# Reordered digits, a fourth low-digit row on GpSimd, roots refined from a quotient, and norms applied upper half first

### What is the reference?

```python
def _layernorm(x, axis=-1, eps=1e-05):
    m = jnp.mean(x, axis=axis, keepdims=True)
    v = jnp.var(x, axis=axis, keepdims=True)
    return (x - m) / jnp.sqrt(v + eps)

def _L0_gnn_ref(x, weight, bias, gumbel):       # x: (64, 128, 1024)
    N, B, T = (1024, 16, 128)
    xp = jnp.transpose(x, (2, 0, 1))
    n = xp.shape[0]
    x_avg = xp.mean(axis=1)
    x_norm = x_avg / jnp.maximum(jnp.linalg.norm(x_avg, axis=-1, keepdims=True), 1e-12)
    sim = (x_norm @ x_norm.T + 1.0) * 0.5
    sim_flat = sim.reshape(-1)
    score0 = sim_flat + gumbel[:, 0]
    score1 = 1.0 - sim_flat + gumbel[:, 1]
    adj = (score0 > score1).astype(xp.dtype).reshape(n, n)
    adj_sym = jnp.clip(adj + adj.T, 0.0, 1.0)
    nmask = jnp.clip(adj_sym + jnp.eye(n, dtype=xp.dtype), 0.0, 1.0)
    common = nmask @ nmask.T
    max_common = common.max()
    valid = adj_sym * (common > 1.0).astype(xp.dtype) > 0
    struct = jnp.where(valid, common / max_common * common, 0.0)
    W = adj * struct
    deg = W.sum(axis=0)
    dinv = jnp.where(deg > 0, deg ** (-0.5), 0.0)
    Wn = dinv[:, None] * W * dinv[None, :]
    xw = jnp.einsum('nbt,to->nbo', xp, weight)
    out = jnp.einsum('sd,sbt->dbt', Wn, xw) + bias
    return jnp.transpose(out, (1, 2, 0))

h = jnp.maximum(_layernorm(x, axis=-1), 0.0)
x = x + _L0_gnn_ref(h, adj, L0_gnn_bias, L0_gnn_gumbel)
```

### What does the change do?

- The layer norm's small chain: instead of a halved root, its reciprocal and one more reciprocal, it takes the reciprocal of (variance + eps) while ScalarE takes the root, multiplies the two, and refines that quotient by one Newton step. A stage follows each of the first six statistics instructions of a group, where the second was skipped.
- The same for both roots of the node factors. The sums of squares are made 64 columns wide instead of 1.
- The turning of the diagonals moves from behind the replication to ahead of the sums of squares, and two of five filler matmuls go.
- Replication, norm and the cosines of block row 7 go upper half first.
- Low digits of row 3 move from VectorE to GpSimd.
- VectorE makes the high digits of row 4 between the first batch's pieces instead of ahead of the second root.
- Batch 3's digits come ahead of batch 2's first sum.

```diff
 
     ACT_HIGH = (5, 6)
-    POOL_LOW = (0, 1, 2)
+    POOL_LOW = (0, 1, 2, 3)
     VECTOR_HIGH = tuple(i for i in range(C) if i not in ACT_HIGH)
...
-            act.wait_ge(s_guard, 1)
-            act.activation(node[:, 1, :], ps[:, COLUMN_BANK, 64:72], ACT.Sqrt).then_inc(s_root, 1)
-
             for k, upper in enumerate((True, False)):
                 act.wait_ge(s_d_turned, k + 1)
                 act.activation(diagonal_slots(upper, 1), by_chunk(ps[:, TURN_BANK + k, :]), ACT.Copy).then_inc(s_d_kept, 1)
+            act.wait_ge(s_guard, 1)
+            act.activation(node[:, 1, :], node[:, 7, :], ACT.Sqrt).then_inc(s_root, 1)
...
+            def guard(t):
+                _, _, guarded, _, _, _, _, var = rows(t)
+                dve.wait_ge(s_mv, t + 1)
+                dve.tensor_scalar(guarded, var, EPS, None, ALU.add).then_inc(s_guarded, 1)
+
             def invert(t):
-                half_, _, _, inv, *_ = rows(t)
+                _, _, guarded, inv, _, _, _, _ = rows(t)
+                dve.wait_ge(s_guarded, t + 1)
+                dve.reciprocal(inv, guarded).then_inc(s_inv, 1)
+
+            def quotient(t):
+                std_, _, _, inv, quot, _, _, _ = rows(t)
                 dve.wait_ge(s_std, t + 1)
-                dve.reciprocal(inv, half_).then_inc(s_inv, 1)
-
-            def quotient(t):
-                _, quot, _, inv, _, var = rows(t)
                 dve.wait_ge(s_inv, t + 1)
-                dve.scalar_tensor_tensor(out=quot, in0=var, scalar=EPS, in1=inv, op0=ALU.add, op1=ALU.mult
-                                         ).then_inc(s_quot, 1)
+                dve.tensor_tensor(quot, inv, std_, ALU.mult).then_inc(s_quot, 1)
 
             def newton(t):
-                half_, quot, std_, *_ = rows(t)
+                std_, slope, _, _, quot, level, mean, _ = rows(t)
                 dve.wait_ge(s_quot, t + 1)
-                dve.scalar_tensor_tensor(out=std_, in0=quot, scalar=0.25, in1=half_, op0=ALU.mult, op1=ALU.add
+                dve.scalar_tensor_tensor(out=slope, in0=quot, scalar=-0.5, in1=std_, op0=ALU.mult, op1=ALU.mult
                                          ).then_inc(s_newton, 1)
-
-            def set_rstd(t):
-                dve.wait_ge(s_newton, t + 1)
-                _, _, std_, inv, *_ = rows(t)
-                dve.reciprocal(rstd[:, batches(t)], std_)
-                dve.reciprocal(inv, std_).then_inc(s_rstd, 1)
-
-            def set_shift(t):
-                _, _, _, inv, mean, _ = rows(t)
-                dve.wait_ge(s_rstd, t + 1)
-                dve.scalar_tensor_tensor(out=shift[:, batches(t)], in0=mean, scalar=-1.0, in1=inv,
-                                         op0=ALU.mult, op1=ALU.mult).then_inc(s_row, 1)
...
-            STAGES = (aggregate, invert, quotient, newton, set_rstd, set_shift)
+                dve.scalar_tensor_tensor(out=level, in0=quot, scalar=-1.0, in1=mean, op0=ALU.mult, op1=ALU.mult
+                                         ).then_inc(s_newton, 1)
+
+            def set_row(t):
+                _, slope, _, _, quot, level, _, _ = rows(t)
+                dve.wait_ge(s_newton, 2 * t + 2)
+                dve.scalar_tensor_tensor(out=rstd[:, batches(t)], in0=slope, scalar=1.5, in1=quot,
+                                         op0=ALU.add, op1=ALU.mult)
+                dve.scalar_tensor_tensor(out=shift[:, batches(t)], in0=slope, scalar=1.5, in1=level,
+                                         op0=ALU.add, op1=ALU.mult).then_inc(s_row, 1)
+
+            STAGES = (aggregate, guard, invert, quotient, newton, set_row)
...
@@ -688,13 +696,13 @@
                     last = long_step(t, c)
                     if c == steps - 1:
                         last.then_inc(s_bn, 1)
-                    if waiting and c != 1:
+                    if waiting:
                         stage, of = waiting.pop(0)
                         stage(of)
                 if t == LAST:
 
-                    waiting.insert(1, (aggregate, t))
-                    waiting += [(stage, t) for stage in STAGES[1:]]
+                    own_stages = [(stage, t) for stage in STAGES]
+                    waiting = [own_stages[0], waiting[0], own_stages[1], waiting[1], *own_stages[2:]]
                 for stage, of in waiting:
                     stage(of)
 
...
@@ -709,27 +717,29 @@
 
             def guarded_root(n, sums, tile, masked):
 
-                guard, slope, square_, mask = (tile[:, 8 * k:8 * (k + 1)] for k in range(4))
-                dve.wait_ge(s_root, n)
-                bump(dve.reciprocal(node[:, 2, :], node[:, 1, :]))
+                inv, quot, factor = (tile[:, 8 * k:8 * (k + 1)] for k in range(3))
+                dve.wait_ge(s_guard, n)
+                bump(dve.reciprocal(inv, node[:, 7, :]))
                 if masked:
-                    bump(dve.scalar_tensor_tensor(out=mask, in0=sums, scalar=0.0, in1=node[:, 8, :],
+                    dve.wait_ge(s_some, 1)
+                    bump(dve.scalar_tensor_tensor(out=node[:, 4, :], in0=sums, scalar=0.0, in1=node[:, 8, :],
                                                   op0=ALU.is_gt, op1=ALU.mult))
                 settle()
-                bump(dve.scalar_tensor_tensor(out=slope, in0=guard, scalar=-0.5, in1=node[:, 2, :],
+                dve.wait_ge(s_root, n)
+                bump(dve.tensor_tensor(quot, inv, node[:, 1, :], ALU.mult))
+                settle()
+                bump(dve.scalar_tensor_tensor(out=node[:, 2, :], in0=quot, scalar=-0.5, in1=node[:, 1, :],
                                               op0=ALU.mult, op1=ALU.mult))
                 if masked:
-                    bump(dve.scalar_tensor_tensor(out=node[:, 7, :], in0=mask, scalar=dmax[:, 2:3], in1=node[:, 2, :],
+                    bump(dve.tensor_tensor(inv, quot, node[:, 4, :], ALU.mult))
+                    bump(dve.scalar_tensor_tensor(out=factor, in0=quot, scalar=dmax[:, 2:3], in1=node[:, 4, :],
                                                   op0=ALU.mult, op1=ALU.mult))
-                    bump(dve.tensor_tensor(node[:, 4, :], mask, node[:, 2, :], ALU.mult))
                 settle()
-                bump(dve.tensor_tensor(square_, slope, node[:, 2, :], ALU.mult))
-                settle()
+                dve.scalar_tensor_tensor(out=node[:, 5, :], in0=node[:, 2, :], scalar=1.5, in1=inv if masked else quot,
+                                         op0=ALU.add, op1=ALU.mult).then_inc(s_scale, 1)
                 if masked:
-                    dve.scalar_tensor_tensor(out=node[:, 9, :], in0=square_, scalar=1.5, in1=node[:, 7, :],
+                    dve.scalar_tensor_tensor(out=node[:, 9, :], in0=node[:, 2, :], scalar=1.5, in1=factor,
                                              op0=ALU.add, op1=ALU.mult).then_inc(s_rows, 1)
-                dve.scalar_tensor_tensor(out=node[:, 5, :], in0=square_, scalar=1.5, in1=node[:, 4 if masked else 2, :],
-                                         op0=ALU.add, op1=ALU.mult).then_inc(s_scale, 1)
 
             dve.wait_ge(s_row, LAST + 1)
             dve.wait_ge(s_kept, OWN)
...
+            dve.tensor_scalar(node[:, 7, :], squares()[:, :, 0], 1e-24, None, ALU.max).then_inc(s_guard, 1)
             guarded_root(1, None, norm_tile, False)
-            for f in range(2):
-                dve.wait_ge(s_rep, f + 1)
+            for k, f in enumerate((1, 0)):
...
+                    for f in (1, 0):
+                        if f == 0:
                             dve.wait_ge(s_dot, 2)
                         for rows, side, done in ((adj[:, i, :], 0, s_adj), (flip(i), 1, s_flip)):
                             last = dve.tensor_tensor(rows[:, half(f)], cosines[:, half(f)],
                                                      threshold_part(i, side, 0)[:, half(f)], ALU.is_gt)
-                            if f:
+                            if f == 0:
                                 last.then_inc(done, 1)
                     dve.wait_ge(s_adj, 1)
                     dve.wait_ge(s_flip, 1)
...
+            degree_tile = ps[:, SUM_BANK, 64:88]
+            dve.tensor_scalar(node[:, 7, :], degrees, dmax[:, 2:3], 1e-6, ALU.mult, ALU.max).then_inc(s_guard, 1)
             guarded_root(2, degrees, degree_tile, True)
 
             def cut(n, cols):
@@ -878,6 +886,8 @@
             for p in range(PIECES):
                 scale_first(p)
                 cut_first(p)
+                if p == 1:
+                    high_digit(4)
             high_digit(7)
             for f in range(2):
...
@@ -921,10 +931,14 @@
             combine(2)
             combine(3)
             for n in range(2, OWN):
+                if n == 2:
+                    cut_all(n + 1)
+                    lower_digits(n + 1)
                 combine(2 * n)
                 if n + 1 < OWN:
-                    cut_all(n + 1)
-                    lower_digits(n + 1)
+                    if n > 2:
+                        cut_all(n + 1)
+                        lower_digits(n + 1)
```

(82 more changed lines are left out.)

### What does the profiler show before the change?

How to read it: one execution, slowest core, us unless ns; L and a number is a source line. 1 busy time by engine, 2 the same in 40 slices (tenths; PEclk the granted TensorE clock), 3 DMA queues, 4 the chain that set the end, 5 groups by cost and what they waited for, 6 DMA issues and landing times.

```text
span 284.2 us, 3954 instructions; the slowest of 8 cores (267.9 to 284.2 us)
## 1 busy us (share of the span) xinstructions
PE 238.2 (84%) x1015; PEld 162.0 (57%) x1018; DVE 207.1 (73%) x448; ACT 153.0 (54%) x214; POOL 144.7 (51%) x89
## 2 busy tenths in 40 slices
PE   0009788988986687998999989999999999999994
PEld 0003244544552232464556678888888888888884
DVE  0699889889889887739937788999327456393825
ACT  2037888989899779312336478803706254361300
POOL 3007877866678769998102160000856464453541
PEclk9999999999999979999888888888888888888887
DMA  6999999999999999995016000000132404132302
GB/s 156 314 317 357 334 348 322 289 323 346 353 332 346 277 327 339 345 334 168 2 50 175 0 2 1 2 1 0 63 98 100 110 38 112 67 105 62 101 37 75
DMA packets 17078, 50.65 MB, mean 178 GB/s; under 512 B 1824, under 2 KB 3744, under 8 KB 16928
## 3 DMA queue, kind: packets, MB, share of 16 engines
q1 hardware_dynamic: 17056, 50.40, 55.3%
HBM read 46.20 MB, written 4.19 MB: 177 GB/s over the span
## 4 chain that ended last, share of the span: by engine, by line
PE 50%; DMA 27%; DVE 8%; issue 6%; ACT 4%; SPq 3%; DVEq 0%; ACTq 0%
PE ps L1146 30%; DMA stream<-x 27%; PE ps L1160 6%; PE ps L1063 6%; ACT stream L485 2%; SPq L364 2%; PE ps L1017 2%; PE ps L974 1%; DVE masked L801 1%; PE ps L1038 1%; PE ps L1093 1%; DVE node_sums L745 1%; DVE graph_bits L780 1%; PE ps L1051 1%; PE ps L977 1%
## 5 line engine op out<-in xcount | busy, mean ns | idle before, releaser
L682 DVE BATCH_NORM_STATS2 stats<-stream 128x6 f32<-128x512 f32 x128 | 84.2, 677 | 18.1 <-DMA stream<-x 17.4
L423 POOL TENSOR_TENSOR node_sums<-node_sums,stream 128x1024 f32<-128x1024 f32 x26 | 61.4, 2363 | 20.5 <-ACT stream L485 18.8
L485 ACT ACTIVATE stream<-stream,shift,rstd 128x1024 f32<-128x1024 f32 x54 | 63.9, 1230 | 11.6 <-DVE shift L672 10.9
L977 PE MATMUL ps<-stream,ident_r 128*128 128x512 f32 x112 | 55.6, 625 | 16.0 <-ACT stream L485 16.0
L977 PEld LDWEIGHTS ps<-stream,ident_r 128*128 128x128 f32 x112 | 19.8, 194 | 46.5 <-issue 46.2
L462 POOL TENSOR_TENSOR total<-total,columns 128x512 f32<-128x512 f32 x13 | 18.3, 1405 | 32.8 <-DVE total L912 32.8
L909 DVE TENSOR_TENSOR first<-first,ps 128x512 f32<-128x512 f32 x13 | 8.9, 682 | 32.8 <-PE ps L1146 32.8
L1146 PE MATMUL ps<-w_high,h_digits 128*128 128x512 f32 x112 | 31.6, 433 | 0.0
L1146 PE MATMUL ps<-w_diff,h_digits 128*128 128x512 f32 x112 | 31.6, 433 | 0.0
L1146 PE MATMUL ps<-w_low,h_digits 128*128 128x512 f32 x104 | 29.4, 434 | 0.0
L977 PE MATMUL ps<-own,ident_r 128*128 128x512 f32 x16 | 10.2, 795 | 22.4 <-ACT own L485 22.4
(11 more groups left out here) (122 smaller groups left out, 382.2 us busy)
## 6 DMA issues: line engine op xcount, KB each, us to landing
stream<-x SPq DMA_DIRECT2D x64, 512.0 KB, 15.7
xres<-x SPq DMA_DIRECT2D x8, 512.0 KB, 5.2
out<-xres SPq DMA_DIRECT2D x15, 256.0 KB, 2.1
thresholds<-edges SPq DMA_DIRECT2D x2, 896.0 KB, 20.7
thresholds<-edges SPq DMA_DIRECT2D x2, 768.0 KB, 21.8
thresholds<-edges SPq DMA_DIRECT2D x2, 640.0 KB, 19.6
stream<-diagonals SPq DMA_DIRECT2D x1, 1024.0 KB, 16.4
thresholds<-edges SPq DMA_DIRECT2D x2, 512.0 KB, 17.2
```

Source lines behind the costliest of these rows:

```text
L423: pool.tensor_tensor(hsum[:, :], hsum[:, :], h_of(p, 0), ALU.add).then_inc(s_pool_sum, 1)
L485: act.activation(h_of(p, b), xin[:, p % XPAIRS, b, :], ACT.Relu, bias=shift[:, n:n + 1], scale=rstd[:, n:n + 1]).then_inc(s_h, 1)
L682: return dve.bn_stats(stats[:, t % 2, c // 2, 6 * f:6 * f + 6], xin[:, p % XPAIRS, b, half(f)])
L977: return pe.matmul(ps[:, f, :], ident[:, :], h_of(p, b)[:, half(f)], start=p == 0, stop=True, skip_group_check=True)
```

### What were the times without the change?

| what | value |
|---|---|
| time, median of 3 runs | 288.25 us (287.24 to 288.97) |
| profiled execution: its own time | 285.85 us |
| its span on the slowest core (core 0) | 284.2 us, granted clock 0.892 |
| span on core 4 of the same execution | 272.0 us, granted clock 0.978 |
| PE busy, slowest core | 238.2 us (84%) |
| DVE busy | 207.1 us (73%) |
| ACT busy | 153.0 us (54%) |
| POOL busy | 144.7 us (51%) |
| x streams in | roughly the first 113 us |

### Did it help?

New time over old: 0.9299, so faster.

| | us | executions |
|---|---|---|
| before, median | 288.38 (287.24 to 288.97) | 4 |
| after, median | 268.39 (267.07 to 281.03) | 4 |
| ratio, with its 95% interval | 0.9299 (0.9214 to 0.9384) | |
| repeated later: after / before | 268.95 / 287.56, ratio 0.9346 (0.9283 to 0.9410) | 4 / 19 |

The kernel became 20 us faster, ten times what was forecast. One of the four executions of after had a pair of cores at a mean granted clock of 0.86 and took 281.03 us, which is the upper end of its range.

What follows compares the result with a forecast made beforehand. The slowest core, at a lowered TensorE clock, was taken to set the time, with gains on the common path around the norms: 0.45 + 0.3 + 0.95 + about 0.3 = 2.0 us, giving 286.2 us (283.6 to 288.2 in 8 of 10 cases).

Steps and rivals of the forecast that it cites:

- The core that sets the time: One like core 0, its TensorE clock lowered in the second half, where products run without a gap from 192.09 us.
- The strongest way to end slower: More filler-like work and denser TensorE lower the slowest core's clock earlier, ending at 289.8 us; over 0.5% slower: 0.06.
- Diagonals earlier and upper half first: Between replication and cosines: diagonals already turned, upper half applied while the lower is replicated; cosines start 0.95 us earlier.
- Layer norm's chain, root chain and the rest: Around the norms: last statistics group 0.45 us, root chain one step less, 0.3 us, the rest about 0.3 us.
- The second root: Loses one dependent step, about 0.3 us, but on core 0 lies under fourteen filler matmuls, so nearly nothing.
- Batch 3's digits: At the products: made earlier they give core 0 nothing; on core 4 they remove TensorE's 1.42 us wait, not setting the time.

### Why was the prediction wrong?

The main cause of the 20 us is TensorE's clock: before, in 38 of 39 executions, at least one pair of cores had a mean granted clock under 0.91 (such an execution is called lowered here), and in the profile such a pair fell to 0.81 near 131 us, at the cosines, and kept it to the end. Such cores ended at 284.8 us (median of 98 core spans), cores of the same executions at full clock at 268.7 us (53), so the fall costs 16 us. With the change it occurred in 1 of 8 executions. What removes it is the part of the change around the norms: alone it brought the kernel to 271.8 us, lowered in 0 of 4 executions, while the roots' part and the digits' part alone stayed lowered in 12 of 12 and 11 of 11. Within that part, making the sums of squares 64 columns wide brought the kernel before from 287.4 to 272.0 us, lowered in 1 of 4 executions against 13 of 13; turning the diagonals ahead of those sums, with two fillers fewer, did so in 3 of 6 executions; taking the upper half first did not (12 of 12 lowered). And taking seven filler matmuls out of the changed kernel (with sums one column wide) had it lowered in 4 of 5 executions at a median of 286.4 us, where it was 1 of 4 at 268.6 us with them, on another chip.

- *The core that sets the time has its clock lowered in the second half; there the products run without a gap.* This is the step that failed. As a reading of the profile it was right, but the sum took the clock as given, and so put at nothing the term that was worth 16 us. That the change could move the clock upward had no place in the range of 283.6 to 288.2 us.
- *The strongest way to end slower: more filler-like work and a denser TensorE lower its clock earlier.* The sign was wrong. Wider sums of squares at the norms, with nothing taken away, kept the clock of the rest up in 3 of 4 executions; fewer fillers there went with a lowered one in 4 of 5.
- *Diagonals earlier and upper half first: 0.95 us.* Right: on core 0 replication to cosines went from 2.97 to 2.08 us, 0.89 us.
- *Layer norm's chain, root chain and the rest: 1.05 us.* The root chain gave 0.2 us instead of 0.3 (core 6, sums to replication), and with the layer norm's and both root chains changed alone, cores at full clock ended 0.4 us earlier, where 0.75 us stood in the sum. Missed was what stands behind the norms: on core 6 VectorE's maximum of row block 7 met a GpSimd instruction and took 2.16 us, and 0.79 us after, since it came at another moment.
- *The second root gives nothing, since it lies under the fillers.* True of a lowered core: from the fillers to replication it took 3.90 us before, and 3.90 us with the chains changed alone. The cores that set the time now are at full clock, where fillers to replication went from 3.89 to 3.49 us (core 6).
- *Batch 3's digits give nothing where the clock is lowered and take away 1.42 us where it is not.* The wait went, but 0.80 us came back at batch 4 (core 4). With the digits' part alone cores at full clock ended 1.3 us earlier, while the lowered cores ended 1.6 us later, because row 3's low digits on GpSimd held up an 8-column instruction of VectorE for 2.11 us.
- At equal clock the whole change is worth 3.5 us (265.2 against 268.7 us), where 2.0 us was forecast. The rest, about 16 us, is the clock: 3.5 + 16.1 = 19.6 us of the 20.0 us measured.

What stays open is how the norms act on the clock. How long TensorE idles there does not decide it by itself. Before the sums of squares and before replication it waits 0.64 and 0.30 us in the kernel before, 0.64 and 0.32 us with the wide sums alone, which removed the fall in 3 of 4 executions, and 0.21 us and nothing with the shorter chains alone, which fell in 12 of 12. That what TensorE is given to do at the norms decides is shown by the wide sums; what about it counts is not shown. A dip to 0.50 goes along with the fall: in the profiles of the six kernels that fell (before, the chains alone, the digits alone, the diagonals alone, upper half first alone, and the one without fillers) one core or more is at 0.50 between 120 and 128 us; in the five profiles without a fall none is. But that is one profile for each kernel, and the cores at 0.50 are not always those that fall: in the profile of before cores 4 and 7 were at 0.50 and cores 0 and 1 fell, though their own clock had been 1.00 from 104 us till then. So that a core at 0.50 is what pulls another one down is only argued. How often the diagonals alone help (3 of 6) isn't settled by so few executions either.

### What carries over to other kernels?

Look at the granted clock of every core before pricing anything: if the slowest cores differ from the others by it and by nothing else, a change's first question is what it does to that clock. A small change of what TensorE does ahead of a dense stage can be worth many times its own length: here the wide sums took the same 2 us as the narrow ones and were worth 15 us by the end. Work that looks free to delete may be holding the clock up; compare over several executions, core by core, and beside the other kernel on the same chip. Before handing work to GpSimd, see which short VectorE instructions on a critical chain will fall into its time.

### What did the runs show of the hardware that had not been expected?

- The fall to 0.81 goes by pairs of cores. In the profile of before cores 0 and 1 are at 0.892 and 0.897 and cores 2 and 3 of the same die at 0.985 and 0.994; in the 38 lowered executions of before one to four of the pairs are down. The Trainium skill, page "TensorE: Matmul & The Clock Gate", section "Seeing it yourself", tells of a peak-current limiter that takes a whole die to 13/16 of the clock, 81.2%, under dense matmuls on three or more of its cores. The share agrees with the 0.81 of the windows; the whole die does not, here it was two cores of four. That it is the same limiter is not shown.
- The same page of the Trainium skill, "TensorE: Matmul & The Clock Gate", in "What's actually happening", calls the lowered clock the default that activity releases. One core's dip to 0.50 after idle time agrees with it (0.80 us busy of 2 us, then 0.50), but six other cores of the same profile had the same wait of 1.62 us and stayed at 1.00. Sums of squares 64 columns wide, which take 1.97 us where one column takes 1.92 us, went without a dip at the norms on any core in the profile of that kernel.
- Once down, a pair stayed at 0.81 to the end of the program in every profile with a fall, about 150 us (core 0 of before, 132 to 284 us).
- A VectorE instruction over 8 columns took 2.11 us instead of 0.16 us, and ended 0.04 us after the GpSimd instruction that ran beside it.
